# Soft mixture of experts after attention: dispatch softmax in two parts, four of five tiles gathered ahead, row logits in two places

### Which function is being tuned?

```python
def ffn(X, slot_params, scale, W_down, b_down, W_up, b_up):   # X: (b, m=640, d=192), 8 experts x 4 slots
    Xn = l2_normalize(X, axis=-1)
    sp = l2_normalize(slot_params, axis=1) * scale
    logits = einsum('bmd,dnp->bmnp', Xn, sp)
    D = softmax(logits, axis=1)                               # dispatch: over the 640 tokens
    C = softmax(logits.reshape(b, m, n * p), axis=2)          # combine: over the 32 slots
    X_tilde = einsum('bmd,bmnp->bnpd', Xn, D)
    H = gelu(einsum('bnpd,ndh->bnph', X_tilde, W_down) + b_down)
    Y_tilde = einsum('bnph,nhd->bnpd', H, W_up) + b_up
    return einsum('bnpd,bmnp->bmd', Y_tilde, C)
```

### What was edited?

The dispatch softmax is computed with a running maximum. The first four tiles are shifted by their own maximum, exponentiated, transposed, gathered and multiplied by `W_down` as part 0; the last tile follows as part 1 with the maximum over all. `exp_rescale` computes the factor between the two maxima, `merge_hidden` scales the first product by it and adds the second, and `invert_sum` does the same for the two sums. The row logits of tiles 0 and 1 are issued right behind `slot_logits(0)`, ahead of the transposes of `y`; those of tiles 2 and 3 stay behind these transposes. The counts of `keep_warm` and the order of the last operations on each engine are changed with it.

```diff
@@ -1222,15 +1222,17 @@
         self.xn = rows.take(TILES, 2 * P)
         self.xt = rows.take(2, TILES * P)
         self.dt, self.cl = rows.take(TILES, NP_), rows.take(TILES, NP_)
-        self.xd, self.ht = rows.take(2, NP_), rows.take(2, NP_)
+        self.ht = rows.take(2, NP_)
+        self.xd = slots.take(2, 2, NP_)
         self.bn, self.st, self.root = rows.take(6), rows.take(TILES, 2), rows.take(2, TILES)
         self.fac, self.cmax, self.csum = rows.take(TILES), rows.take(TILES), rows.take(TILES)
 
         self.ed = slots.take(NTOK)[self.SLOTS]
         self.ct_hi, self.ct_lo = (slots.take(NTOK, dt=BF16)[self.SLOTS] for _ in range(2))
-        self.hr = slots.take(self.HALL)[self.SLOTS]
+        self.hr, self.hr_first = (slots.take(self.HALL)[self.SLOTS] for _ in range(2))
         self.yr_hi, self.yr_lo = (slots.take(DIM, dt=BF16)[self.SLOTS] for _ in range(2))
-        self.top, self.nmax, self.rs, self.warm = slots.take(2)[self.SLOTS], *(slots.take(1)[self.SLOTS] for _ in range(3))
+        self.top, self.nmax, self.sums = (slots.take(2)[self.SLOTS] for _ in range(3))
+        self.rescale, self.rs, self.warm = (slots.take(1)[self.SLOTS] for _ in range(3))
 
         self.ps = ps
         self.lt = ps[self.SLOTS, 4:6, :].rearrange("p b n -> p (b n)")
@@ -1239,10 +1241,11 @@
         self.dturned_at = ps[:, 2, 0:TILES * NP_]
         self.xd_at = [ps[:, 0, 0:NP_], ps[0:TAIL + 1, 1, 0:NP_]]
         self.ct_at = [ps[self.SLOTS, 3, 0:self.PARTS[0][1] * P], ps[self.SLOTS, 2, 2 * P:3 * P]]
-        self.down_at, self.up_at = ps[self.SLOTS, 6, 256:256 + self.HALL], ps[self.SLOTS, 6, 0:DIM]
+        self.down_at = [ps[self.SLOTS, 6 + n, 256:256 + self.HALL] for n in range(2)]
+        self.up_at = ps[self.SLOTS, 6, 0:DIM]
         self.ht_at = [ps[:, 7, 256:256 + NP_], ps[0:self.REST, 7, 256 + NP_:256 + 2 * NP_]]
-        names = ("pads chain aggr var roots norm turned xt_ready lt lc nmax exped rrec dturned dt_ready xtilde xd_first xd_rest "
-                 "cshift cexp cready cturned ct_hi_ready ct_lo_ready down hid hturned ht_ready up yr_hi_ready yr_lo_ready "
+        names = ("pads chain aggr var roots norm turned xt_ready lt lc nmax exped rescaled rrec dturned dt_ready xtilde xd_first xd_rest "
+                 "cshift cexp cready cturned ct_hi_ready ct_lo_ready down first_moved merged hid hturned ht_ready up yr_hi_ready yr_lo_ready "
                  "mixed added out_done").split()
         self.s = {n: sem("ff_" + n) for n in names}
         self.chained = 0
@@ -1298,13 +1301,14 @@
 
     def first_maximum(self, dve):
         dve.wait_ge(self.s["lt"], 1)
-        self.nc.vector.tensor_reduce(self.top[:, 0:1], self.lt[:, 0:self.PARTS[0][1] * P], AX_X, ALU.max)
+        self.chain(dve, self.nc.vector.tensor_reduce(self.top[:, 0:1], self.lt[:, 0:self.PARTS[0][1] * P], AX_X, ALU.max))
+        self.nc.vector.tensor_scalar(self.nmax[:, 0:1], self.top[:, 0:1], -1.0, None, ALU.mult).then_inc(self.s["nmax"], 1)
 
     def maximum(self, dve):
 
         dve.wait_ge(self.s["lt"], 2)
         self.chain(dve, self.nc.vector.tensor_reduce(self.top[:, 1:2], self.lt[:, self.PARTS[1][0] * P:NTOK], AX_X, ALU.max))
-        self.nc.vector.tensor_scalar(self.nmax, self.top[:, 1:2], self.top[:, 0:1], -1.0, ALU.max,
+        self.nc.vector.tensor_scalar(self.nmax[:, 1:2], self.top[:, 1:2], self.top[:, 0:1], -1.0, ALU.max,
                                      ALU.mult).then_inc(self.s["nmax"], 1)
 
     def shift_combine(self, dve, part):
@@ -1324,11 +1328,26 @@
                                      self.csum[:, n].unsqueeze(2).broadcast_to([P, n.stop - n.start, NP_]),
                                      ALU.mult).then_inc(self.s["cready"], 1)
 
-    def dispatch(self, dve):
-        dve.wait_ge(self.s["exped"], 1)
+    def dispatch(self, dve, part):
+        first, stop = self.PARTS[part]
+        dve.wait_ge(self.s["dturned"], part + 1)
+        self.nc.vector.tensor_copy(self.dt[:, first:stop].rearrange("p t n -> p (t n)"),
+                                   self.dturned_at[:, first * NP_:stop * NP_]).then_inc(self.s["dt_ready"], 1)
+
+    def invert_sum(self, dve):
+
+        dve.wait_ge(self.s["exped"], 2)
+        dve.wait_ge(self.s["rescaled"], 1)
+        self.chain(dve, self.nc.vector.tensor_scalar(self.rs, self.sums[:, 0:1], self.rescale[:, 0:1], self.sums[:, 1:2],
+                                                     ALU.mult, ALU.add))
         self.nc.vector.reciprocal(self.rs, self.rs).then_inc(self.s["rrec"], 1)
-        dve.wait_ge(self.s["dturned"], 1)
-        self.nc.vector.tensor_copy(self.dt.rearrange("p t n -> p (t n)"), self.dturned_at).then_inc(self.s["dt_ready"], 1)
+
+    def merge_hidden(self, dve):
+
+        dve.wait_ge(self.s["first_moved"], 1)
+        dve.wait_ge(self.s["down"], 2)
+        self.nc.vector.scalar_tensor_tensor(out=self.hr, in0=self.hr_first, scalar=self.rescale[:, 0:1], in1=self.down_at[1],
+                                            op0=ALU.mult, op1=ALU.add).then_inc(self.s["merged"], 1)
 
     def low_combine(self, dve, part):
         first, stop = self.PARTS[part]
@@ -1338,8 +1357,8 @@
                                      ALU.subtract).then_inc(self.s["ct_lo_ready"], 1)
 
     def rest_of_contents(self, dve):
-        dve.wait_ge(self.s["xtilde"], 1)
-        self.nc.vector.tensor_copy(self.xd[0:TAIL + 1, 1, :], self.xd_at[1]).then_inc(self.s["xd_rest"], 1)
+        dve.wait_ge(self.s["xtilde"], 2)
+        self.nc.vector.tensor_copy(self.xd[0:TAIL + 1, 1, 1, :], self.xd_at[1]).then_inc(self.s["xd_rest"], 1)
 
     def mask_hidden(self, dve):
 
@@ -1378,27 +1397,33 @@
             last = self.nc.tensor.matmul(self.lt[:, cols], sl[rows, k, :], self.xt[rows, k, cols], start=k == 0, stop=k == 1)
         last.then_inc(self.s["lt"], 1)
 
-    def row_logits(self, pe, part):
+    def row_logits(self, pe, part, tiles):
         first, stop = self.PARTS[part]
         sl = self.ex['sl']
-        for t in range(first, stop):
+        if tiles.start == 0:
+            pe.wait_ge(self.att.s["y_moved"], 2 * TILES)
+        for t in tiles:
             for k, rows in self.CHUNKS:
                 last = self.nc.tensor.matmul(self.lc[part][:, t - first, :], self.xt[rows, k, t * P:(t + 1) * P], sl[rows, k, :],
                                              start=k == 0, stop=k == 1)
-        last.then_inc(self.s["lc"], 1)
-
-    def turn_dispatch(self, pe):
-        pe.wait_ge(self.s["exped"], 1)
-        for t in range(TILES):
+        if tiles.stop == stop:
+            last.then_inc(self.s["lc"], 1)
+
+    def turn_dispatch(self, pe, part):
+        pe.wait_ge(self.s["exped"], part + 1)
+        for t in range(*self.PARTS[part]):
             last = self.nc.tensor.transpose(self.dturned_at[:, t * NP_:(t + 1) * NP_], self.ed[:, t * P:(t + 1) * P],
                                             self.ident[self.SLOTS, self.SLOTS])
         last.then_inc(self.s["dturned"], 1)
 
-    def gather(self, pe):
-        pe.wait_ge(self.s["dt_ready"], 1)
+    def gather(self, pe, part):
+        first, stop = self.PARTS[part]
+        pe.wait_ge(self.s["dt_ready"], part + 1)
+        if part == 0:
+            pe.wait_ge(self.att.s["h_done"], TILES)
         for out, cols in zip(self.xd_at, (slice(0, P), slice(P, DIM + 1))):
-            for t in range(TILES):
-                last = self.nc.tensor.matmul(out, self.xn[:, t, cols], self.dt[:, t, :], start=t == 0, stop=t == TILES - 1)
+            for t in range(first, stop):
+                last = self.nc.tensor.matmul(out, self.xn[:, t, cols], self.dt[:, t, :], start=t == first, stop=t == stop - 1)
         last.then_inc(self.s["xtilde"], 1)
 
     def turn_combine(self, pe, part):
@@ -1408,14 +1433,15 @@
             last = self.nc.tensor.transpose(self.ct_at[part][:, (t - first) * P:(t - first + 1) * P], self.cl[:, t, :], self.ident)
         last.then_inc(self.s["cturned"], 1)
 
-    def down(self, pe):
+    def down(self, pe, part):
         wd = self.ex['wd'].rearrange("p k n h -> p k (n h)")
-        pe.wait_ge(self.s["cshift"], len(self.PARTS))
-        pe.wait_ge(self.s["xd_first"], 1)
-        self.nc.tensor.matmul(self.down_at, self.xd[:, 0, :], wd[:, 0], start=True, stop=False)
-        pe.wait_ge(self.s["xd_rest"], 1)
+        pe.wait_ge(self.s["cshift"], part + 1)
+        pe.wait_ge(self.s["xd_first"], part + 1)
+        self.nc.tensor.matmul(self.down_at[part], self.xd[:, part, 0, :], wd[:, 0], start=True, stop=False)
+        pe.wait_ge(self.s["xd_rest"], part + 1)
         rows = slice(0, TAIL + 1)
-        self.nc.tensor.matmul(self.down_at, self.xd[rows, 1, :], wd[rows, 1], start=False, stop=True).then_inc(self.s["down"], 1)
+        self.nc.tensor.matmul(self.down_at[part], self.xd[rows, part, 1, :], wd[rows, 1], start=False,
+                              stop=True).then_inc(self.s["down"], 1)
 
     def turn_hidden(self, pe):
         pe.wait_ge(self.s["hid"], 1)
@@ -1449,9 +1475,25 @@
```

(69 more changed lines are left out.)

### Where does the old version spend its time?

How to read it: one execution, slowest core, us unless ns; L and a number is a source line. 1 busy time by engine, 2 the same in 40 slices (tenths; PEclk the granted TensorE clock), 3 DMA queues, 4 the chain that set the end, 5 groups by cost and what they waited for, 6 DMA issues and landing times.

```text
span 348.9 us, 7544 instructions; the slowest of 8 cores (344.9 to 348.9 us)
## 1 busy us (share of the span) xinstructions
PE 327.8 (94%) x2769; PEld 233.9 (67%) x2769; DVE 263.2 (75%) x549; ACT 268.2 (77%) x454; POOL 183.7 (53%) x188
## 2 busy tenths in 40 slices
PE   0899999989999999999999999999999999899996
PEld 0776886678778776665667666676676666564864
DVE  1799979979757886899968788687977789554432
ACT  4999999968659988888798888978889887701340
POOL 4000400027999798999876657566666666410000
PEclk9999999999999999999999999999999999999895
DMA  7999979769000122212211213122121123220001
GB/s 174 309 327 339 324 200 336 250 158 303 18 0 2 27 45 47 44 26 48 48 34 36 45 26 63 29 47 47 23 48 35 36 46 54 39 47 0 0 2 56
DMA packets 41012, 32.61 MB, mean 93 GB/s; under 512 B 34128, under 2 KB 35344, under 8 KB 40720
## 3 DMA queue, kind: packets, MB, share of 16 engines
q1 hardware_dynamic: 40976, 32.14, 34.5%
HBM read 23.77 MB, written 0.49 MB: 70 GB/s over the span
## 4 chain that ended last, share of the span: by engine, by line
PE 79%; DVE 7%; issue 6%; ACT 4%; DMA 1%; POOL 1%; POOLq 0%; SPq 0%; DVEq 0%; ACTq 0%
PE banks L849 33%; PE banks L248 10%; PE banks L522 4%; PE banks L812 3%; PE banks L260 3%; PE banks L420 2%; PE banks L829 2%; PE banks L830 2%; PE banks L831 2%; PE banks L798 2%; PE banks L801 2%; PE banks L800 2%; PE banks L799 2%; PE banks L802 2%; DVE large L217 2%
## 5 line engine op out<-in xcount | busy, mean ns | idle before, releaser
L849 PE MATMUL banks<-large,sources 128*128 128x384 bf16 x720 | 128.6, 331 | 1.8 <-DVE sources L1038 1.8
L934 ACT ACTIVATE sources<-banks,fixed 64x384 f32<-64x384 f32 x160 | 106.7, 667 | 19.2 <-PE banks L812 16.9
L849 PEld LDWEIGHTS banks<-large,sources 128*128 128x128 bf16 x720 | 66.6, 96 | 50.2 <-issue 2.0
L1114 POOL TENSOR_TENSOR sources<-sources 128x384 bf16<-128x384 f32 x80 | 69.5, 873 | 42.4 <-ACT sources L934 41.9
L1107 POOL TENSOR_TENSOR heads<-heads,fixed 128x6 f32<-128x6 f32 x40 | 56.6, 1414 | 8.8 <-DVE heads L999 8.8
L248 PE MATMUL banks<-large 128*128 128x384 bf16 (+1 forms) x252 | 45.6, 337 | 11.5 <-ACT large L179 11.0
L248 PEld LDWEIGHTS banks<-large 128*128 128x128 bf16 (+1 forms) x252 | 30.6, 132 | 23.2 <-issue 13.1
L999 DVE TENSOR_REDUCE heads<-heads 128x6 f32<-128x390 f32 x40 | 22.3, 557 | 26.7 <-ACT heads L921 26.7
L660 POOL TENSOR_TENSOR large<-large 128x768 bf16<-128x768 f32 (+1 forms) x26 | 39.8, 1547 | 4.4 <-DVE fixed L341 4.4
L317 POOL TENSOR_TENSOR fixed<-fixed 128x2 f32<-128x2 f32 (+1 forms) x3 | 1.3, 433 | 64.6 <-DVE fixed L332 64.6
L1027 DVE TENSOR_TENSOR sources<-sources 128x384 bf16<-128x384 f32 x40 | 23.5, 587 | 8.6 <-ACT sources L944 8.5
(11 more groups left out here) (172 smaller groups left out, 637.4 us busy)
## 6 DMA issues: line engine op xcount, KB each, us to landing
large<-in_wf SPq DMA_DIRECT2D x24, 384.0 KB, 9.1
large<-in_tok_w SPq DMA_DIRECT2D x9, 576.0 KB, 13.5
sources<-in_wq_t SPq DMA_DIRECT2D x1, 3072.0 KB, 27.2
large<-in_x SPq DMA_DIRECT2D x6, 384.0 KB, 13.0
kv_weights<-in_kv_w SPq DMA_DIRECT2D x1, 1536.0 KB, 23.6
sources<-sources SPq DMA_TRANSPOSE x40, 2.8
large<-in_wo SPq DMA_DIRECT2D x1, 576.0 KB, 12.6
fixed<-in_bf SPq DMA_DIRECT2D x1, 384.0 KB, 16.5
```

The source lines that it names most:

```text
L849: last = self.nc.tensor.matmul(self.ps_y[:, half, 0:self.HC], lhs, rhs[:, c, half * self.HC:(half + 1) * self.HC], start=c == 0 and n == 0 ...
L934: last = self.nc.scalar.activation(self.phi[sign * DH:(sign + 1) * DH, k % 2, :, head, :], self.turned_at(k)[rows, 0:self.PAIRS * P].rearr ...
L1114: self.nc.gpsimd.tensor_tensor(self.phi_lo[:, k % 2, :, head], self.phi[:, k % 2, :, head], self.phi_hi[:, k % 2, :, head], ALU.subtract). ...
```

### What were the times without the change?

| | |
|---|---|
| time, median of 3 runs | 350.62 us (350.5 to 350.67) |
| the profiled execution's own time | 350.65 us |
| its span on the slowest core (core 4) | 348.9 us |
| spans of the eight cores | 344.9 to 348.9 us |
| mean granted TensorE clock, core 5 (shortest) and core 4 (longest) | 0.999 and 0.980 |
| TensorE busy, share of the span | 94% |
| VectorE, ScalarE, GpSimd busy | 75%, 77%, 53% |

### Faster or slower?

Change in run time: +1.4%.

The changed kernel takes 355.94 us (median of four executions, 354.94 to 356.84) against 350.56 us for the kernel before, measured with it. The ratio is 1.0145, 95% interval 1.0117 to 1.0174: slower by 5.1 us (0.0145 of 350.56; the two medians lie 5.4 us apart). The prediction named 351.8 us and a range up to 353.4.

The account below looks back on a forecast made before the run. The prediction took one serial chain, from the last output projection to the mix, as the bound, with the early gather paying only inside its waits. Terms 0.3 + 1.2 - 0.4 gave about +1.1 us: 351.8 us, range 349.8 to 353.4.

Parts of the forecast that it names:

- Half of the row logits ahead of the transposes of y delay these, but the projection ends only about 0.3 us later.: Up to the projection: 1.42 us of row logits make y 1.4 us later, but the projection ends 0.3 us later.
- The early gather and four spare products hold the last tile's transposes up by 1.2 us.: After h's update: 1.5 us of gather and 1.0 us of spares; transposes from 331.27 to about 332.8, 1.2 us in the sum.
- From the last tile's transposes to the Gelu about 7.7 us instead of 8.07.: Last tile's transposes to hidden layer: with 1.5 us less gather and the merge on VectorE, about 7.7 us, 0.4 us saved.
- The Gelu's table load, behind the copy of the first product, delays the copy of the contents.: On ScalarE before the hidden layer: the 1.28 us load starts only after the first product's copy; the contents' copy queues behind.
- The clock could be kept busy by the new order and give time back (349.5 us).: TensorE's clock, halved from about 339 us on the slowest core: if kept busy everywhere, about 349.5 us; faster given 0.22.

### Why was the prediction wrong in size?

The main cause of the 5.1 us is TensorE's clock. Between the last tile's transposes and the hidden layer's Gelu the kernel before has 0.95 to 1.00 on all eight cores; the changed kernel is at 0.50, 1.2 GHz, through the whole stage on three of its eight cores, the slowest among them, and the stage takes 10.84 us there against 7.25 us on its cores that kept 0.96 to 1.00. Four spare products put back right behind the projection brought the ratio to the kernel before from 1.0145 down to 1.0038 in four of seven executions; in the other three (357.7 to 358.8 us) one or two cores were long still, at mean clocks of 0.955 to 0.969. Taking spare products away from the kernel before alone, six for ten and none for four, cost 0.65% with the clock of this stage at 0.54 to 0.73. The changed kernel came out slower, as forecast, but only about 1.3 of the 5.1 us is the loss that the forecast reasoned for.

Point by point, as the prediction put it:

- *Half of the row logits ahead of the transposes of y delay these, but the projection ends only about 0.3 us later.* Nearly right: from the first expert transposes to the projection it was 7.20 us before and 7.25 us after on the slowest cores, and from there to h 3.10 and 3.03 us. On cores at full clock it was 7.03 us on both sides, and 1.76 became 1.94 us: 0.2 us.
- *The early gather and four spare products hold the last tile's transposes up by 1.2 us.* Right. From the update of h to these transposes 2.87 us became 4.20 us at full clock, +1.33; on the slowest core, where the clock was already falling, 4.42. Without the four products it was 2.85 to 3.23 us.
- *From the last tile's transposes to the Gelu about 7.7 us instead of 8.07.* This is the step that failed. It took the clock as given and priced every record at the duration that it had in the kernel before, where this stage ran at 2.4 GHz. At that clock the arithmetic holds: 7.25 us measured, better than forecast. On the slowest cores it is 10.84 us. The term was short by 3.1 us, and the sum with it: +1.1 forecast, +5.1 measured. The rest, some 0.8 us, lies ahead of this layer on the slowest core and stays unexplained.
- *The Gelu's table load, behind the copy of the first product, delays the copy of the contents.* It does so where the clock is full: on such a core the load starts at 335.21 and the copy runs at 337.09, directly behind ScalarE's other copies, while the gather's last records had begun at 336.1 and took 0.5. On the slowest core the gather itself ended later, at 341.19, and the copy followed at 341.23. The Trainium skill, page "ScalarE: Activation LUTs", section "What ACT_TABLE_LOAD costs", gives about 1283 ns for the load and a further drain of about 1380 ns. The trace agrees with the load, 1.28 us, and shows no such drain in ScalarE's rows: the load begins 0.02 us after the operation before it, and the next operation begins at 336.50, 0.01 us after the load's end. Here the measured 1.28 us is the cost.
- *The clock could be kept busy by the new order and give time back (349.5 us).* This did not happen. The clock was seen as a chance only, and only for the last 7 us, where the kernel before already had lost it on half of its cores. That it could be lost in the stage ahead, where it was full, was not weighed, although the change cuts the spare products behind the projection from ten to six and sets all of them behind the exponential. All eight cores of the kernel after are at 0.50 to 0.57 in the last stage, which costs the slowest core nothing (7.13 and 7.08 us).

What is left with the four products back and the clock nearly held, 0.38% or 1.3 us (interval 0.7 to 2.0), is about what the forecast had for the whole. At full clock the order of the work is a small loss by itself: 0.2 us up to h and 1.33 us ahead of the transposes, against about half a microsecond saved behind them (7.78 us on most cores before, 7.25 us after).

The Trainium skill, page "TensorE: Matmul & The Clock Gate", Part 1, section "What's actually happening", says that a gate sets TensorE's clock by how busy the engine has recently been. The runs agree: with nothing changed but spare products, the stage's clock went from 0.95 or more to 0.54 to 0.73 in the kernel before, and on the slowest cores from 0.50 to 0.89 or more in the changed one. A wait alone does not explain the fall: of four cores that waited the same 1.06 us for the exponential one had 0.50 in the stage and the others 0.88 to 1.00, and two of the three slowest cores had no such wait. What part the early gather has in it was not isolated; it stays open.

### What carries over to other kernels?

Spare products are part of the timing, not decoration: when work is moved into the gaps that they filled, look at the granted clock of the stages behind, on every core, before adding up durations. A sum of durations from rows holds only at the clock of those rows. A wait put into TensorE's list should have its spare products ahead of it, where they run in the wait (here 4.20 us from h to the transposes with them and without, at full clock), and not ahead of an operation that is ready (here 4.20 us with them, 3.23 without).

### What did the runs show that was not expected?

On a core of the changed kernel the clock fell while TensorE worked without a gap, in the middle of a group of eight spare records (1.89 us, against 1.14 at full clock): the granted clock was 1.00 up to 330.2 us and 0.50 from 330.4 us on, 2.2 us or more after the wait of 1.06 us had ended at 327.95. During that wait and right behind it the clock was still 1.00. So the place where instructions get slow is not the place where the engine idled.

Cores that run the same program on the same data sizes differ by 5 us in this layer: 27.26 to 32.64 us over the eight cores of the changed kernel, and they differ by the stages in which each had its clock halved. The slowest core sets the time, so a rare fall on one core counts in full. One traced core of the changed kernel with seven spare products put back, in both places, was at 0.50 from the projection to the end and took 37.2 us for the layer where the others took 26.0 to 28.2; so spare products do not rule such a fall out.
